# A two-layer graph network: the second layer gathers rows of h and applies the relation weights after the sum

## The edit

`table2` now holds h itself, 3125 rows of 256, and layer two gathers with the same indices as layer one. The products per tile, the turning of h and the stores of 8 x 256 rows leave layer one. In layer two every block gets its own one-hot of 128 columns (8 relations x 16 destinations); TensorE multiplies the block's rows by it, VectorE adds the result (2 x 8 x 16 columns) at the block's offset into `z_sum`, which holds 8 relations x 140 destinations for a group of 16 blocks. One group later TensorE multiplies `z_sum` by the eight weights (32 matmuls of 140 columns, in four parts set between the next group's windows), VectorE adds the product to `acc`, and ScalarE clears `z_sum`. The column number of each edge and the offset of each block are worked out at the start; data for which 16 or 140 destinations don't suffice take another path, behind a flag.

```diff
-    table2 = nc.dram_tensor("table2", (N, NREL * F), f32, kind="Internal").ap()
+    table2 = nc.dram_tensor("table2", (N, F), f32, kind="Internal").ap()
...
@@ block.sync: stores
-                for q in range(2):
-                    sp.wait_ge(prod_kept_a, t * 2 + (q + 4))
-                    sp.wait_ge(prod_kept_d, t * 2 + (q + 4))
-                    for lo, hi in SPLIT:
-                        sp.dma_start(table2[ds(t * T + lo, hi - lo), 1024 * q:1024 * (q + 1)],
-                                     rows2[lo:hi, 2 * q:2 * q + 2, :].rearrange("p c n -> p (c n)")
-                                     ).then_inc(table2_out[q], 16)
+                sp.wait_ge(h2_ready, t + 2)
+                for lo, hi in SPLIT:
+                    sp.dma_start(table2[ds(t * T + lo, hi - lo), :],
+                                 h_sb[lo:hi, ds(t, 1), :].rearrange("p a f -> p (a f)")).then_inc(table2_out, 16)
...
@@ block.gpsimd: column numbers, ahead of the gathers
+            pool.wait_ge(z_spans, 1)
+            step(pool.tensor_scalar(z_g, z_g, float(ZW - 1), None, ALU.min))
+            step(pool.tensor_tensor(z_g, z_g, kind_g, ALU.add))
...
-            gather_pass(1, table2_rows, 0)
+            gather_pass(1, table2[:, :], 0)
...
@@ block.vector, layer two
+            def z_hots(i, v):
+                dve.tensor_tensor(z_hot[:, v, :, :], iota[:, 0:NZ].unsqueeze(1).broadcast_to([P, BPW, NZ]),
+                                  z_t[:, :, ds(i * WPI + v, 1)].broadcast_to([P, BPW, NZ]),
+                                  ALU.is_equal).then_inc(hot_ready[1], 1)
...
+            def add_group(i, par):
+                base, done = group_loader(group_i[0:1, ds(i, 1), :].rearrange("p a q -> p (a q)"))
+                for v in range(WPI):
+                    off = off_loader(off_i[0:1, ds((i * WPI + v) * BPW, BPW)])
+                    for k in range(BPW):
+                        n, s = (i * WPI + v) * BPW + k, (v * BPW + k) % 8
+                        if v == 0 and k == 0:
+                            dve.wait_ge(z_cleared, i + 1)
+                        if k % 2 == 0:
+                            dve.wait_ge(z_summed, n + 2)
+                        at = z_sum[par][:, :, ds(off[k], ZW)]
+                        dve.tensor_tensor(at, at, bank[s // 2][:, 256 * (s % 2):256 * (s % 2) + 256].rearrange(
+                            "p (m w) -> p m w", w=ZW), ALU.add).then_inc(z_added, 1)
+                        dve.wait_ge(z_added, n + 9)
+                    z_hots(i + 1, v)
+                    if v % 2 == 1 and not (isinstance(i, int) and i == 0):
+                        add_product(i - 1, v // 2, base)
+                return done
...
@@ block.tensor: ahead of old_gates
+            pe.wait_ge(z_spans, 1)
+            pe.wait_ge(passes_ready, 1)
+            pe.transpose(bank[6][0:1, 2 * P:2 * P + NG], span[0:NG, 1:2], ident[0:NG, 0:NG])
+            pe.wait_ge(turned_kept, 8)
+            pe.wait_ge(z_kept, 1)
+            turn_edges(5, z_g, edges_turned)
             pe.wait_ge(turned_kept, 12)
+            pe.wait_ge(z_rows_kept, 1)
...
@@ block.tensor, layer one: turn_h2 and product are gone; layer two
+            def z_window(i, v):
+                pe.wait_ge(hot_ready[1], i * WPI + (v + 1))
+                pe.wait_ge(gathered[1][v], i * (16 * BPW) + 16 * BPW)
+                for k in range(BPW):
+                    s = (v * BPW + k) % 8
+                    if k % 2 == 0:
+                        pe.wait_ge(z_added, (i * WPI + v) * BPW + (k + 2))
+                    for h in range(H):
+                        last = pe.matmul(bank[s // 2][:, 256 * (s % 2) + P * h:256 * (s % 2) + P * (h + 1)],
+                                         ring[:, BPW * v + k, P * h:P * (h + 1)], z_hot[:, v, k, :],
+                                         start=True, stop=True)
+                    last.then_inc(z_summed, 1)
+
+            def z_times_w(i, par, part):
+                h, kinds = part // 2, range(4 * (part % 2), 4 * (part % 2) + 4)
+                if part == 0:
+                    pe.wait_ge(z_added, i * 16 + 24)
+                if part % 2 == 0:
+                    pe.wait_ge(z_out, i * 2 + (h + 1))
+                for r in kinds:
+                    for k in range(H):
+                        last = pe.matmul(bank[4 + h][:, 0:GW], wr[:, k, F * r + P * h:F * r + P * (h + 1)],
+                                         z_sum[par][:, NREL * k + r, :], start=(r == 0 and k == 0),
+                                         stop=(r == NREL - 1 and k == H - 1))
+                if part % 2 == 1:
+                    last.then_inc(z_product, 1)
+
+            def z_group(i, par):
+                for v in range(WPI):
+                    if v == 3:
+                        z_times_w(i - 1, 1 - par, 3)
+                    z_window(i, v)
+                    if v < 3:
+                        z_times_w(i - 1, 1 - par, v)
...
-            with pe.Fori(0, NIT) as i:
-                sum_windows(1, 0, i)
```

More of the change, by code:

```diff
@@ L19 @@
 NPASS_R = -(-N // RW)
-APAD = N + 75
+ZW, GW = 16, 140
+NZ = NREL * ZW
+APAD = N + GW
 SLOTS = WPI * BPW
@@ L169, in gnn_kernel @@
         dst_i, src_i, rel_i = (ebuf(i).bitcast(i32) for i in range(3))
-        ew_g, src8_g, rel_g, src_g, idx2_g = (ebuf(i) for i in range(3, 8))
+        ew_g, z_g, rel_g, src_g, kind_g = (ebuf(i) for i in range(3, 8))
         s_all = scr_b[0:T, 0:N]
@@ L177, in gnn_kernel @@
         s_tile = scr_b[:, 2048:2048 + H * T].rearrange("p (h n) -> p h n", h=H)
-        rows2 = scr_b[:, 0:4 * 512].rearrange("p (c n) -> p c n", c=4)
+        z_sum = [scr_b[:, H * NREL * GW * i:H * NREL * GW * (i + 1)].rearrange("p (m w) -> p m w", w=GW)
+                 for i in range(2)]
+        wide_sum = scr_b[:, 0:H * NREL * W].rearrange("p (m w) -> p m w", w=W)
         bank = [ctx.enter_context(nc.psum_tensor(f"bank{i}", [P, 512], f32)) for i in range(8)]
@@ L371, in _ @@
             pool.memset(acc[:, :, :], 0.0).then_inc(cleared, 1)
-            for q in range(2):
-                pool.wait_ge(table2_out[q], 2 * 16 * NT)
-            gather_pass(1, table2_rows, 0)
-            with pool.If(n_pass > 1):
-                with pool.Fori(1, n_pass) as w:
-                    gather_pass(1, table2_rows, w)
+            pool.wait_ge(table2_out, 2 * 16 * NT)
+            gather_pass(1, table2[:, :], 0)
+            pool.wait_ge(z_ready, 1)
+            n_wide = pool.value_load(z_pass[0:1, 0:1], min_val=1, max_val=NPASS + 1)
+            with pool.If(n_wide > 1):
+                with pool.Fori(1, n_wide) as w:
+                    gather_pass(1, table2[:, :], w)
             pool.sem_inc(gate_p, 1)
@@ L546, in _, with turn @@
             more = act.value_load(passes[0:1, 2:3], min_val=0, max_val=1)
-            pending = act.value_load(taken_one[0:1, EARLY - GROUPS * GT - 1, 1:2], min_val=0, max_val=1)
-            def turn(i0, first, end, t, take, took):
+            def turn(i0, first, end, t, take):
                 for n, s in enumerate(range(first, end)):
@@ L563, in turn @@
                             norm_root(t)
+                    if n == 2:
+                        with act.If(take > 0):
                             norm_relu(t)
[L565 to L569, removed]
                 act.sem_inc(gate_a, 1)
+            act.wait_ge(rank_used, NT)
             with act.Fori(0, GROUPS) as g:
@@ L574, in _ @@
                 for j, (first, end) in enumerate(TURNS):
-                    turn(g * GIT + FIRST_IT, first, end, g * GT + j, flags[j + 1], flags[j])
+                    turn(g * GIT + FIRST_IT, first, end, g * GT + j, flags[j + 1])
             with act.Fori(SINGLE_IT, NIT) as i:
-                took, take = load_two(taken_one[0:1, ds(i - SINGLE_IT, 1), 0:2].rearrange("p a q -> p (a q)"))
-                turn(i, 0, WPI, i - LAG, take, took)
+                _, take = load_two(taken_one[0:1, ds(i - SINGLE_IT, 1), 0:2].rearrange("p a q -> p (a q)"))
@@ L579, in _ @@
+                turn(i, 0, WPI, i - LAG, take)
             stage_more(0, src_t, n_pass)
-            with act.If(pending > 0):
-                keep_rows(EARLY - 1, 0)
             act.wait_ge(agg_done[0], 1)
             act.sem_inc(gate_a, 1)
[L585 to L589, removed]
-            act.sem_inc(gate_a, 1)
[L591 to L598, removed]
@@ L599, in _, with clear_sums @@
-            act.sem_inc(gate_a, 1)
[L600 to L607, removed]
+            with act.Fori(t0, NT) as t:
+                take_tile(t)
+                norm_root(t)
+                norm_relu(t)
+            act.sem_inc(gate_a, 1)
+            def clear_sums(par):
+                act.activation(z_sum[par], iota[:, 0:GW].unsqueeze(1).broadcast_to([P, H * NREL, GW]), ACT.Copy,
+                               scale=0.0).then_inc(z_cleared, 1)
@@ new lines, in stage_group @@
+            def stage_group(i):
+                for v in range(WPI):
+                    act.wait_ge(z_summed, (i * WPI + v) * BPW + BPW)
```

(183 more changed lines are left out.)

203 lines of the change are left out of this document (129 added, 74 removed).

## What the kernel has to compute

```python
h = relu(layernorm(x))
x = x + gcn(h, edges, edge_weight, gru(...))       # first layer
h = relu(layernorm(x))
all_h = einsum('ni,rio->nro', h, weight)           # second layer: 8 products per node
msg = all_h[src, rel]
agg = segment_sum(msg, dst)
x = x + (agg - mean(agg)) * rsqrt(var(agg) + 1e-5) * gamma + beta
```

## The kernel as it stood

| | before |
|---|---|
| measured, median of 3 | 1188.62 us |
| profiled execution, its time / its span | 1186.75 us / 1185.0 us |
| PE busy / weight loads busy | 927.5 us (78%) / 774.4 us (65%) |
| DVE busy | 370.2 us (31%) |
| ACT busy | 290.2 us (24%) |
| POOL busy | 805.0 us (68%) |
| gathers (line 355) | 832, 950 ns mean, 790.6 us busy |
| granted TensorE clock, mean | 0.691 |
| granted clock from 230 to 600 us / from 620 to 1150 us | 0.92 / 0.51 |
| chain that ended last | POOL 33%, issue 28%, PE 25%, DMA 5%, DVE 5% |

### One profiled run, no edit

One profiled execution on the slowest core, in us unless ns is written; L12 is line 12 of the kernel. 1 busy time (PEld: TensorE's weight loads), 2 busy tenths in 40 slices (PEclk: granted clock), 3 DMA queues, 4 the chain that ended last, 5 costly groups with the idle time before them and its releaser, 6 DMA issues.

```text
span 1185.0 us, 16700 instructions
## 1 busy us (share of the span) xinstructions
PE 927.5 (78%) x4478; PEld 774.4 (65%) x4479; DVE 370.2 (31%) x1181; ACT 290.2 (24%) x787; POOL 805.0 (68%) x854
## 2 busy tenths in 40 slices
PE   1696999899999899899885777777777777777774
PEld 0566999666666666566643766666666667776664
DVE  7846666423333242433231111111111111111114
ACT  4772354233433244333230000000000000000003
POOL 2075677777777777777724777777777777777770
PEclk9765668779999899999896555555555555555556
DMA  9337333346555565555533333333333333333334
GB/s 218 110 98 204 89 100 102 104 141 174 172 159 174 158 175 173 171 163 171 158 95 112 106 106 104 104 106 104 104 106 105 104 105 106 103 105 106 104 104 118
DMA packets 63111, 151.78 MB, mean 128 GB/s; under 512 B 16044, under 2 KB 29647, under 8 KB 62935
## 3 DMA queue, kind: packets, MB, share of 16 engines
q0 software_dynamic: 39936, 109.11, 31.9%
q1 hardware_dynamic: 22604, 41.28, 11.8%
q10 hardware_dynamic: 520, 0.85, 0.3%
HBM read 119.16 MB, written 32.01 MB: 128 GB/s over the span
## 4 chain that ended last, share of the span: by engine, by line
POOL 33%; issue 28%; PE 25%; DMA 5%; DVE 5%; ACT 2%; DVEq 1%; POOLq 1%; SPq 0%; ACTq 0%
POOL ring L355 33%; PE bank L1198 11%; PE bank L1301 6%; DMA ring<-table,idx_now 4%; PE bank L1227 3%; PE bank L1219 2%; DVE scr_a L685 1%; PE bank L1284 1%; DMA scr_b<-score_row 1%; PE bank L1178 1%; ACT scr_a L439 1%; ACT L486 0%; PE bank L1162 0%; PE bank L1363 0%; DVE x_sb L1102 0%
## 5 line engine op out<-in xcount | busy, mean ns | idle before, releaser
L355 POOL DMA_INDIRECT ring<-table,idx_now x832 | 790.6, 950 | 299.8 <-issue 278.1
L1198 PE MATMUL bank<-onehot,ring 128*128 128x40 f32 x3328 | 606.9, 359 | 189.1 <-DMA ring<-table,idx_now 188.9
L1198 PEld LDWEIGHTS bank<-onehot,ring 128*128 128x128 f32 x3328 | 593.4, 275 | 239.9 <-DVE onehot L815 119.7
L838 DVE TENSOR_TENSOR acc<-acc,bank 128x80 f32 x208 | 49.5, 238 | 626.1 <-PE bank L1198 604.8
L1301 PE MATMUL bank<-scr_a,h_t 128*125 128x512 f32 x400 | 200.3, 635 | 1.2 <-issue 1.2
L460 ACT ACTIVATE idx_now<-idx_t 128x4 int32 x104 | 21.6, 208 | 510.0 <-PE bank L1198 510.0
L1301 PEld LDWEIGHTS bank<-scr_a,h_t 128*125 128x125 f32 x400 | 77.1, 203 | 70.3 <-issue 67.1
L815 DVE TENSOR_TENSOR onehot<-iota_w,rel_t 128x160 f32<-128x160 f32 x192 | 62.2, 325 | 26.7 <-DVE acc L838 8.2
L460 ACT ACTIVATE idx_now<-src_t 128x4 int32 (+1 forms) x104 | 21.6, 208 | 179.9 <-PE bank L1198 175.7
L1004 DVE COPY scr_b<-bank 125x512 f32<-125x512 f32 x50 | 34.6, 692 | 61.5 <-PE bank L1301 58.5
L486 ACT ACT_TABLE_LOAD x24 | 30.8, 1283 | 79.6 <-DVE ln L992 79.6
(11 more groups left out here) (219 smaller groups left out, 466.4 us busy)
## 6 DMA issues: line engine op xcount, KB each, us to landing
table<-scr_b SPq DMA_DIRECT2D x50, 448.0 KB
ring<-table,idx_now POOLq DMA_INDIRECT x832, 2.7
table<-scr_a SPq DMA_DIRECT2D x5, 560.0 KB
table<-scr_b SPq DMA_DIRECT2D x50, 52.0 KB
out_dram<-x_sb SPq DMA_DIRECT2D x5, 448.0 KB
scr_a<-in_L_gnn_weight_dram SPq DMA_DIRECT2D x2, 1024.0 KB, 16.7
x_sb<-in_x_dram SPq DMA_DIRECT2D x1, 1568.0 KB
scr_b<-score_row SPq DMA_DIRECT2D x1, 1367.2 KB
```

Of the source, the lines that this page charges most:

```text
L355: pool.indirect_dma_start(ring[:, BPW * v + k, :], None, table, bass.IndirectOffsetOnAxis(ap=idx_now[:, v, k:k + 1], axis=0),).then_inc(ga ...
L838: dve.tensor_tensor(at, at, win[v], ALU.add).then_inc(win_added[L], 1)
L1198: last = pe.matmul(win[v][:, h, :], ring[:, BPW * v + k, P * h:P * (h + 1)], onehot[:, v, k, :], start=(k == 0), stop=(k == BPW - 1))
```

## Timing with the edit

The edit cost 1.9% of the run time.

The kernel became slower: 1214.43 us (median of 4 runs, 1212.70 to 1216.23) against 1190.44 us for the kernel before (now a median of 4 runs, 1187.35 to 1198.21), a ratio of 1.0192 with a 95% interval of 1.0138 to 1.0245. The medians lie 24.0 us apart. The profiled execution spans 1213.6 us, 28.6 us more than that of the kernel before, which was a short one (1186.75 us).

| start or end, us | before | after | growth of the stage |
|---|---|---|---|
| last gather of layer one starts | 595.43 | 609.89 | +14.5 |
| first gather of layer two starts | 636.19 | 639.01 | -11.6 |
| last gather of layer two starts | 1155.06 | 1175.07 | +17.2 |
| end of the span | 1185.0 | 1213.6 | +8.6 |

What follows compares the result with a forecast made beforehand. GpSimd's row gathers, 1.25 us each, were taken to bound both layers. With -16 us between the layers, +10 at the tail and +3 at the start, the sum was -3 us: 1186 us, range 1166 to 1222.

Steps and rivals of the forecast that it cites:

- Layer two: Second layer's gathers: all kept, rows of the same length, 5.0 us a window; VectorE under 4 us; no time added.
- The start: Start of the kernel: new transposes wait for the pass flags ahead of the old gates, about +3 us.
- Between the layers: Last gather of layer one to first of layer two: two tiles' products and stores leave the 40.8 us, -16 us.
- The tail: End of the kernel: the last group's 64 passes add 7.5 us or twice that, about +10 us.
- TensorE in layer two: Second layer's windows: 117 ns a pass, 3.7 us of the 5.0 at full clock, 7.4 at half.
- The way given as the strongest to the other side: Layer two: TensorE half the time or more at half clock, windows 5.5 us, near 1240 us; slower by over 1%: 0.28.
- Layer one: First layer: taking the eight products per tile out frees TensorE but moves no time; gathers keep their cadence.

## Looking back

### Why the prediction was wrong

The forecast was 1186 us, no change, as the sum of -16 us between the layers, +10 us at the tail, +3 us at the start and nothing in layer two. The kernel took 1214.43 us, 1.92% slower. The cause is two losses of about equal size. In layer two VectorE's new one-hot holds up GpSimd's gathers: with one source of that operation moved to PSUM the kernel took 16.8 us less. At the start a new wait leaves TensorE idle, and the GRU's products behind it then run at half the rate: with the wait put behind them the kernel took 18.1 us less. Taking away both, with the rest of the change left in place, brought the ratio to the kernel before from 1.0192 to 0.9933.

**Layer two: 0 forecast, +17.2 us measured. This step failed.** The forecast said that the gathers set the pace, that the change keeps all of them, with rows of the same length, and that VectorE stays under 4 us of a window's 5.0. It put nothing on the length of a gather. The first holds: GpSimd never waits for a window. The last holds too (VectorE was busy 240.9 of 480 us; one add of a block's 256 columns into `z_sum` took 422 ns, forecast 0.45 us), but it asks only whether VectorE itself keeps up. What VectorE does to GpSimd was not asked. The new one-hot reads two SBUF sources for 0.69 us; a gather that starts inside it ends 0.82 us after it, so 49 of layer two's 416 gathers take up to 1.45 us instead of 0.95. VectorE being busy as such doesn't do it: none of 95 gathers that started inside an add, which has one source in SBUF and one in PSUM, took over 0.95 us. With the constant source of the one-hot copied to PSUM, nothing else changed, the starts of the 416 gathers spanned 518.85 us instead of 536.06 and the kernel ran 16.8 us faster. The Trainium skill, page "GPSIMD Engine Reference", section "1. Specifications", lists the SBUF interfaces of GpSimd as shared with VectorE, with contention from VectorE instructions that have two SBUF inputs; the traces agree, with 49 of the 50 gathers stretched that started inside such a one-hot at least 0.13 us before its end and, with one source in PSUM, 0 of 31. The one-hot of the kernel before had two SBUF sources too. At 0.33 us it fell between two gather starts in layer two (in one window at 1097.04 to 1097.37, with gathers at 1096.29 and 1097.54). Only one gather started inside one, 0.14 us before its end, and none was stretched. So length and phase decide, and a count of VectorE's busy time shows neither.

The trace of the kernel before showed the effect in layer one, ahead of any change (VectorE's operation, then the gather; start us, us):

```profile
65.23 0.43 DVE L909 CUSTOM_DVE_ANT_0 oh_rank<-h_sb,pbc 125x256 f32<-125x256 f32 x1
65.31 1.17 POOL L355 DMA_INDIRECT ring<-table,idx_now  x1 [0.30 <-issue]
```

There 22 of 416 gathers took 1.01 to 1.20 us and ended 0.81 to 0.82 us after a VectorE operation in which they had started, all but one of these operations with two SBUF tensors as sources. They cost 3.2 us in all, which a mean of 950 ns hides.

**The start: +3 us forecast, +14.9 us measured. This term was mis-sized.** The forecast priced only the new transposes' wait ahead of the old gates, the GRU's products with the old weights. That was about right: the old gates started 4.0 us later. But TensorE had idled for 5.09 us by then and ran the old gates at half the rate, 21.1 us instead of 13.1, and the first window waits for them: it started 12.1 us later. The gather with number 48 (counted from 0), from which on layer one's delay stays, was 14.93 us late. With the wait put behind the gates they took 11.0 us, and that gather started 0.51 us early. With both losses taken away the first window started as early, and that gather was 2.43 us late, so some 3 us of this stage differ between executions for reasons that no run shows. The granted clock in the profile tells the same: 1.00 while the first gates ran before the change (58.8 to 60.5 us), 0.87 over the idle time with it (58.0 to 62.6 us), 0.50 behind that (62.7 to 66.4 us). The Trainium skill, page "TensorE: Matmul & The Clock Gate", Part 1, says that "the default state is throttled, and activity releases the throttle"; the trace agrees as far as the 5.09 us of idle time stand ahead of passes that took 0.94 us each instead of 0.47. It doesn't where TensorE was at work: in the kernel before, the clock fell (0.56 over 64.4 to 67.6 us) with no idle time in the records since 50.99 us, so idle time isn't shown to be the only cause.

**Between the layers: -16 us forecast, -11.6 us measured.** The mechanism held, the products and their stores are off the path. (40.8 us down to the 24 estimated would be -16.8 and not -16.) A remaining tile, of which there are two, was priced at 6 us and took 8.5, which is the difference. In the loop over these tiles ScalarE loads its function table twice per tile (1.28 us each, for the copy and for the root), and the tile's product runs at the half clock (2.08 us).

**The tail: +10 us forecast, +8.6 us measured.** The last group's 64 passes took 7.91 us at the full clock, where 7.5 were forecast.

**TensorE in layer two: about right.** 117 ns a pass at the full clock was the forecast; 16 passes took 2.05 and 2.07 us, 128 and 129 ns each, so a window costs 4.1 us of the 5.0 and not 3.7. The way given as the strongest to the other side, windows of 5.5 us because TensorE stays at the half clock, did not come: the granted clock was 0.93 from 660 to 1140 us, and no gather waited for a window. The loss came by another way, at the start of single gathers.

**Layer one: right.** Taking 200 us of TensorE's work out of it changed no gather: from the gather with number 48 on, the delay against the kernel before stays at 14.4 to 15.0 us.

### What to carry to other kernels

Where one engine's issue rate sets the time, look at what a new operation of another engine does to it, not only at whether that other engine has time to spare. Rows of unchanged number but longer mean time, with no more idle time ahead of them, point to a shared resource: line up the starts of the long ones with what else runs. Where one of an operation's two sources is a constant, it can lie in PSUM: here that left the operation as long as it was and gave 16.8 us back. A wait ahead of TensorE's work at the start can cost some times its own length, when the work behind it is on the path and then runs at half the rate (here the gates started 4.0 us later and the first window 12.1); move such a wait behind the work.

### What the runs showed of the hardware

- A gather's issue by GpSimd was held by a VectorE operation with two SBUF sources when it started inside one, 0.06 us or more after its start: then it ended 0.82 us after the operation (49 gathers of the changed kernel's layer two). A gather that started 0.02 us ahead of the operation kept its 0.95 us, and so did one that started 0.04 us into it, where the operation took 0.76 us instead of 0.69. An operation of the same length, 0.69 us, with one source in PSUM held none of 31.
- The granted clock of layer one fell from 0.92 (230 to 600 us) to 0.51 in the same stretch when the products were taken out, with TensorE still busy 300.2 of 370 us by the records (340.2 before). At half the rate a window of 16 passes takes 3.6 us of the 5.0 that its four gathers take, so nothing was lost.
